# A two-layer gated attention and expert kernel: token list written in two parts, two input loads and the fallback's bias rows moved, the opening's softmax sums one piece later

## The diff under test

The list is written in two parts: counts, places and stores of the first 24 groups of tokens (tiles 0 to 5) in step 5, and of the last 8 in step 6, where the counts and places are worked out again. The load of the last tile's input in step 5 is issued ahead of that step's other loads, and the one in the half tile three weight loads sooner and ahead of the list loads. The bias rows are added to the fallback sums by VectorE, in place of two matmuls. The scores, norms and fallback terms of step 5 stand at other pieces, as do the norm's statistics of the half tile (9 for 8). In step 15, each softmax sum and the multiplication behind it stand a piece later, the last sum goes to the opening, the four value splits stand together in piece 15, and the opening's value products no longer wait for a free bank.

```diff
@@ -526,12 +526,13 @@
             if j == 11:
                 pool.wait_ge(piece_done, before + 10)
                 clear_values(pool)
-            if j >= 13:
-                normalise(0, 0, j - 13)
+            if j >= 14:
+                normalise(0, 0, j - 14)
 
         def opening():
             if final:
-                normalise(0, 0, SUB - 1)
+                for i in (2, 3):
+                    normalise(0, 0, i)
                 pool.wait_ge(rows_done, 3)
             else:
                 clear_keys(pool)
@@ -901,14 +902,15 @@
                 weights_lo(0, wq_hl)
             if 11 <= j < 11 + SUB:
                 softmax_shift(0, 0, 0, j - 11)
-            if j >= 12:
-                softmax_sum(0, 0, j - 12)
-            if j >= 14:
-                for k in range(2 * j - 28, 2 * j - 26):
+            if j == 15:
+                for k in range(KC):
                     values_lo(dve, k)
+            if j >= 13:
+                softmax_sum(0, 0, j - 13)
 
         def opening():
             if final:
+                softmax_sum(0, 0, SUB - 1)
                 for use in BEHIND:
                     if use[0] == VALUE:
                         add_bias_v(use[1])
@@ -1040,7 +1042,7 @@
         def open_use(kind, a):
             k = OPENING.index((kind, a))
             to = open_bank(kind, a)
-            if final and kind != XT and k > 1:
+            if final and kind in (KEY, XT_0, QT) and k > 1:
                 pe.wait_ge(free, k - 1)
             if kind == XT_0:
                 mm = turn_x(0, a, to)
@@ -1191,7 +1193,9 @@
     ALL_SCATTERED = 16 * (LIST // P)
     AHEAD, FAR_AHEAD, RING = 3, 8, 4
     LISTS_AFTER, EARLY = 15, 2
-    PLACED, PLANNED = 10, 20
+    EARLY_GROUPS = SUB * (NS - 1)
+    EARLY_PLACED, PLACED, PLANNED = 10, 20, 30
+    ALL_TERMS = 4 * NT + 2
     xv, ov, x2v = (m[0:TOK, :].rearrange("(t s p) d -> t p s d", s=SUB, p=P) for m in (x1, x1s, x2))
 
     stage = at("ml_stage", [P, RING, 1032], STAGE_AT)
@@ -1334,10 +1338,7 @@
         def next_x(s):
             if is_at(s, NS - 1):
                 return
-            sp.wait_ge(scored, SUB * (s + 1))
-            if is_at(s, NS - 2):
-                sp.dma_start(x, xv[NS]).then_inc(x_loaded, 16)
-                sp.wait_ge(scored, SUB * (s + 2))
+            sp.wait_ge(scored, SUB * (s + 2 if is_at(s, NS - 2) else s + 1))
             sp.dma_start(x, xv[s + 1]).then_inc(x_loaded, 16)
             if is_at(s, NS - 2):
                 sp.wait_ge(fall_terms, 4 * (s + 1))
@@ -1379,6 +1380,10 @@
                     sp.dma_start(x1s[NS * TILE:TOK, :].rearrange("(p r) d -> p (r d)", p=P),
                                  x1[NS * TILE:TOK, :].rearrange("(p r) d -> p (r d)", p=P)).then_inc(copied, 16)
                 else:
+                    if is_at(s, NS - 2):
+                        sp.wait_ge(scored, SUB * (s + 1))
+                        sp.wait_ge(turn_full, KC * s)
+                        sp.dma_start(x, xv[NS]).then_inc(x_loaded, 16)
                     shared_loads(s)
                     next_x(s)
                 if is_at(s, NS - 1):
@@ -1412,9 +1417,9 @@
                     if more:
                         sp.wait_ge(x_gathered, 64 * (s - NS + 1))
                         sp.dma_start(x_list[:, 0:groups(s + 1)], next_rows).then_inc(x_list_in, 16)
-                    else:
-                        sp.wait_ge(turn_full, KC * s)
-                        sp.dma_start(x, xv[NS]).then_inc(x_loaded, 16)
+                if j == LISTS_AFTER - 3 and not more:
+                    sp.wait_ge(turn_full, KC * s)
+                    sp.dma_start(x, xv[NS]).then_inc(x_loaded, 16)
         tiles_loop(sp, body)
 
     def late_store(sp):
@@ -1487,10 +1492,10 @@
         def split(s, j, streamed):
             split_lo(pool, s, j, streamed)
 
-        def first_lists():
-
-            pool.wait_ge(chain, PLACED)
-            for g in range(GROUPS):
+        def first_lists(placed, groups):
+
+            pool.wait_ge(chain, placed)
+            for g in groups:
                 pool.indirect_dma_start(
                     out=order, out_offset=bass.IndirectOffsetOnAxis(ap=place[:, g:g + 1], axis=0),
                     in_=token[:, g:g + 1], in_offset=None).then_inc(scattered, 16)
@@ -1500,6 +1505,7 @@
         pool.memset(upto[:, :], 1.0).then_inc(order_made, 1)
         pool.memset(ones[:, :], 1.0).then_inc(order_made, 1)
         pool.memset(zeros[:, :], 0.0).then_inc(order_made, 1)
+        pool.memset(is_second[:, :], 0.0).then_inc(order_made, 1)
         pool.iota(token[:, :], pattern=[[P, GROUPS]], base=0, channel_multiplier=1).then_inc(order_made, 1)
         pool.iota(first_half[:, :], pattern=[[TILE // HALF, NT]], base=0, channel_multiplier=0).then_inc(order_made, 1)
         pool.wait_ge(order_made, 2)
@@ -1520,8 +1526,10 @@
                     split(s + 1, j + FAR_AHEAD - CH, True)
                 if is_at(s, NS - 2) and j == 2:
                     norm_rstd(EXTRA)
+                if is_at(s, NS - 2) and j == 3:
+                    first_lists(EARLY_PLACED, range(EARLY_GROUPS))
                 if is_at(s, NS - 1) and j == 0:
-                    first_lists()
+                    first_lists(PLACED, range(EARLY_GROUPS, GROUPS))
                 if is_at(s, NS - 1) and j == 1:
                     pool.wait_ge(turn_full, KC * (NS - 1))
                     pool.wait_ge(scored, SUB * NT)
@@ -1581,7 +1589,7 @@
             for j in range(CH):
                 if is_at(s, NS - 2) and j == 4:
                     norm(EXTRA, NS)
-                if more and j == (13 if is_at(s, NS - 1) else 12 if is_at(s, NS - 2) else 11):
+                if more and j == (13 if is_at(s, NS - 1) else 11):
                     norm(next_norm(s, kind), s + 1)
                 act.wait_ge(hid_full, CH * s + j + 1)
                 if not (isinstance(s, int) and CH * s + j < 2):
@@ -1660,20 +1668,31 @@
             dve.scalar_tensor_tensor(out=to, in0=other[:, n, 0:D], scalar=relu_b1[:, n:n + 1], in1=to,
                                      op0=ALU.mult, op1=ALU.add).then_inc(fall_terms, 1)
 
+        def fall_biases():
+            dve.wait_ge(bias_in, 16)
+            dve.wait_ge(fall_terms, 4 * NT)
+            for e in range(2):
+                dve.tensor_tensor(fall_sum[0:3, e, :], fall_sum[0:3, e, :], bias3[:, :], ALU.add).then_inc(fall_terms, 1)
+
         def fall_rows():
             for e in range(2):
                 dve.wait_ge(fall_full, e + 1)
                 dve.tensor_scalar(fall_sum[:, e, :], turn_bank[e][:, :], gate[:, 2:3], None,
                                   ALU.mult).then_inc(fall_row, 1)
 
-        def places():
-            done = [0]
+        done = [0]
+
+        def places(to):
+
+            if done[0] == EARLY_PLACED:
+                dve.wait_ge(counted, 4)
+            else:
+                dve.wait_ge(counted, 2)
 
             def link(ins):
                 done[0] += 1
                 ins.then_inc(chain, 1)
                 dve.wait_ge(chain, done[0])
-            dve.wait_ge(counted, 2)
             link(dve.tensor_copy(totals[:, :], turn_bank[1][:, 0:GROUPS]))
             link(dve.tensor_tensor_scan(before[:, :], totals[:, :], zeros[:, :], 0.0, ALU.add, ALU.add))
             link(dve.tensor_tensor(rank[:, :], before[:, :], totals[:, :], ALU.subtract))
@@ -1684,7 +1703,9 @@
             link(dve.tensor_tensor(spot[:, :], spot[:, :], is_second[:, :], ALU.mult))
             link(dve.tensor_tensor(spot[:, :], spot[:, :], token_f[:, :], ALU.add))
             link(dve.tensor_tensor(spot[:, :], spot[:, :], rank[:, :], ALU.subtract))
-            link(dve.tensor_copy(place[:, :], spot[:, :]))
+            link(dve.tensor_copy(place[:, to], spot[:, to]))
+            if done[0] == EARLY_PLACED:
+                return
 
             of_second = before[0:1, GROUPS - 1:GROUPS]
             link(dve.tensor_copy(first_f[:, :], first_half[:, :]))
@@ -1701,10 +1722,10 @@
             link(dve.tensor_copy(start_i[:, :], start_f[:, :]))
             link(dve.tensor_copy(expert_i[:, :], expert_f[:, :]))
 
-        dve.wait_ge(order_made, 7)
+        dve.wait_ge(order_made, 8)
 
         SCORED_AT = {12: (0,), 13: (1,), 14: (2, 3)}
-        SCORED_BEHIND_EXTRA = {13: (0,), 14: (1, 2), 15: (3,)}
+        EXTRA_SCORED_AT = {5: (0, 1), 6: (2, 3)}
 
         def body(s, kind):
             n = groups(s) * P
@@ -1717,9 +1738,9 @@
                     norm_stats(EXTRA, NS, False, NS - 1)
                 if with_extra and j == 3:
                     norm_shift(EXTRA)
-                if more and j == (11 if is_at(s, NS - 1) else 10 if with_extra else 8):
+                if more and j == (11 if is_at(s, NS - 1) else 9 if with_extra or is_at(s, HALF_TILE) else 8):
                     norm_stats(next_norm(s, kind), s + 1, to_routed, loads)
-                if more and j == (12 if is_at(s, NS - 1) else 11 if with_extra else 10):
+                if more and j == (12 if is_at(s, NS - 1) else 10):
```

(34 more changed lines are left out.)

## The computation

```python
x = x + tanh(g_xattn[0]) * xattn0(layernorm(x), ctx, ...)
x = x + tanh(g_ffn[0])   * ffn0(layernorm(x), ...)
x = x + tanh(g_xattn[1]) * xattn1(layernorm(x), ctx, ...)
x = x + tanh(g_ffn[1])   * ffn1(layernorm(x), ...)

def ffn0(x, gate_w, w1, b1, w2, b2, sw1, sb1, sw2, sb2):   # x: 4096 x 512, two experts, hidden 2048
    top1 = argmax(softmax(x @ gate_w.T))
    masked = x[None] * one_hot(top1)                       # zero rows for the expert that is not chosen
    h = relu(einsum('end,edh->enh', masked, w1) + b1)
    routing = (einsum('enh,ehd->end', h, w2) + b2).sum(0)  # so the other expert adds relu(b1) @ w2 + b2
    return routing + relu(x @ sw1 + sb1) @ sw2 + sb2
```

## Where the time went without the edit

| what | value |
|---|---|
| median of three runs | 2194.42 us (2191.75 to 2194.46) |
| profiled execution: own time, span | 2195.79 us, 2194.1 us |
| busy: TensorE, VectorE, ScalarE, GpSimd | 2138.3, 1024.9, 918.3, 935.9 us |
| TensorE busy in 600 to 950 us | 344.31 of 350 us |
| TensorE busy in 950 to 1000 us | 46.07 of 50 us |
| TensorE busy in 1400 to 1800 us | 391.90 of 400 us |
| TensorE busy in 1800 to 1900 us | 95.75 of 100 us |
| TensorE's waits for `ml_h` in 840 to 1000 / 1400 to 1800 / 1800 to 1900 us | 3.9 / 7.2 (longest 6.9) / 2.0 us |
| a 128x512 matmul in the chain that ended last | 0.23 us; 0.43 us behind waits |
| an order store in that chain (L1494), with the issue behind it | 0.96 + 0.30 us |
| fallback sums on TensorE at 937 us: two L1817, two L1818 | 1.02 us, 1.12 us |

### Its profile

The page is one execution under the profiler, slowest core; times in us unless marked ns, Lnnn a source line. Parts: engine busy times, 40 slices in busy tenths (PEclk is TensorE's granted clock), DMA queues, the critical chain, the costliest instruction groups (busy, mean ns, idle before and its releaser), DMA issues.

```text
span 2194.1 us, 28859 instructions
## 1 busy us (share of the span) xinstructions
PE 2138.3 (97%) x10334; PEld 1787.4 (81%) x10334; DVE 1024.9 (47%) x1704; ACT 918.3 (42%) x1366; POOL 935.9 (43%) x810
## 2 busy tenths in 40 slices
PE   8999999999999999999999999999999899999995
PEld 7888888888888878878888888888888788888884
DVE  7888885323323234322222222222222235889887
ACT  5444544422222222244444444444444553455452
POOL 2322144200000000546566575665665841268785
PEclk9999999999999999999999999999999999999998
DMA  7132234212022021344444353453443651321312
GB/s 249 44 106 83 87 124 154 82 54 77 0 77 76 0 77 39 78 144 140 116 140 147 102 157 106 143 158 103 150 123 113 209 190 49 120 63 63 125 43 77
DMA packets 116095, 229.64 MB, mean 105 GB/s; under 512 B 36873, under 2 KB 37914, under 8 KB 115741
## 3 DMA queue, kind: packets, MB, share of 16 engines
q1 hardware_dynamic: 106828, 201.79, 29.6%
q0 software_dynamic: 9184, 26.76, 3.5%
HBM read 187.59 MB, written 40.93 MB: 104 GB/s over the span
## 4 chain that ended last, share of the span: by engine, by line
PE 82%; DVE 7%; POOL 4%; issue 3%; DMA 2%; ACT 1%; SPq 0%; POOLq 0%; DVEq 0%; ACTq 0%
PE bank L117 15%; PE bank L119 14%; PE bank L118 14%; PE pair L117 11%; PE pair L119 11%; PE pair L118 11%; PE bank L1140 2%; POOL order L1494 1%; PE pair L1774 1%; DVE a_mass L799 1%; POOL a_prob L469 1%; PE bank L1003 1%; DVE a_top L792 1%; DMA x_tiles<-x 1%; DVE a_res L853 1%
## 5 line engine op out<-in xcount | busy, mean ns | idle before, releaser
L1438 DVE TENSOR_TENSOR ml_h<-pair,ml_h 128x512 fp32r<-128x512 f32 (+1 forms) x272 | 183.5, 675 | 915.3 <-ACT pair L1590 914.8
L1590 ACT ACTIVATE ml_h<-pair,ml_b 128x512 fp32r<-128x512 f32 (+1 forms) x272 | 184.2, 677 | 846.3 <-PE pair L119 846.3
L117 PE MATMUL bank<-ml_w,ml_h 128*128 128x512 f32 x1056 | 417.1, 395 | 17.5 <-DVE ml_h L1438 17.5
L1430 POOL TENSOR_TENSOR ml_w<-ml_stage,ml_w 128x1024 fp32r<-128x1024 f32 x176 | 422.3, 2399 | 0.0
L117 PE MATMUL pair<-xt,ml_w 128*128 128x512 f32 (+1 forms) x1088 | 417.1, 383 | 0.1
L118 PE MATMUL pair<-xt,ml_w 128*128 128x512 f32 (+1 forms) x1088 | 417.0, 383 | 0.0
L119 PE MATMUL pair<-xt,ml_w 128*128 128x512 f32 (+1 forms) x1088 | 416.9, 383 | 0.0
L119 PE MATMUL bank<-ml_w,ml_h 128*128 128x512 f32 x1056 | 413.5, 392 | 0.0
L118 PE MATMUL bank<-ml_w,ml_h 128*128 128x512 f32 x1056 | 413.3, 391 | 0.0
L117 PEld LDWEIGHTS bank<-ml_w,ml_h 128*128 128x128 f32 x1056 | 199.6, 189 | 59.9 <-DVE ml_h L1438 19.2
L117 PEld LDWEIGHTS pair<-xt,ml_w 128*128 128x128 f32 x1088 | 205.0, 188 | 40.9 <-POOL ml_w L1430 0.5
(11 more groups left out here) (201 smaller groups left out, 3327.4 us busy)
## 6 DMA issues: line engine op xcount, KB each, us to landing
ml_stage<-w_all SPq DMA_DIRECT2D x176, 512.5 KB, 3.6
x_tiles<-x SPq DMA_DIRECT2D x23, 1024.0 KB, 6.6
a_res<-x SPq DMA_DIRECT2D x16, 1024.0 KB, 8.0
ml_other<-w_all SPq DMA_DIRECT2D x32, 256.5 KB, 5.9
ml_res<-x SPq DMA_DIRECT2D x8, 1024.0 KB, 5.6
x<-a_res SPq DMA_DIRECT2D x7, 1024.0 KB, 4.4
x1s<-ml_res SPq DMA_DIRECT2D x7, 1024.0 KB, 4.3
out<-a_res SPq DMA_DIRECT2D x7, 1024.0 KB, 4.5
```

Source lines behind the costliest of these rows:

```text
L117: pe.matmul(out, w[0], x[1], start=start, stop=False)
L1430: pool.tensor_tensor(w[:, 1], stage[:, ring, 0:2 * D], w[:, 0].bitcast(F32), ALU.subtract).then_inc(w_ready, 1)
L1438: dve.tensor_tensor(h_hl[:, j % 2, 1, 0:n], hid_bank[j % 2][:, 0:n], h_hl[:, j % 2, 0, 0:n].bitcast(F32), ALU.subtract).then_inc(hid_ready, 1)
L1590: last = act.activation(dst, hid_bank[j % 2][:, 0:n], ACT.Relu, bias=b1[:, j:j + 1])
```

## Expected

TensorE, busy 2138 of 2194 us, was taken to set the time; gains of 6 + 6 + 2.2 + 1.5 + 3 = 18.7 us gave 2176 us, with 2169, 2179 or, if not faster, 2194 as alternatives.

## Measured

Faster: a run takes 0.71% less time than it did.

The changed kernel takes 2177.84 us, the median of four runs (2176.05 to 2179.88), against 2193.67 us (2191.75 to 2194.46) for the kernel before beside it: a ratio of 0.9929, 95% interval 0.9912 to 0.9947, so 15.8 us faster. The profiled execution has a span of 2177.7 us against 2194.1.

The account below looks back on a forecast made before the run.

Parts of the forecast that it names:

- the half tile's wait: Largest wait, 6.9 us, on an input now loading well before; only 1.5 us credited, 2169 us total if it vanishes wholly.
- the opening of layer 1: Value splits and the second value product's wait: first query product 3 us sooner, not 6; total 2179 us if nothing.
- The early load and the list in two parts: Last tile's input about 10 us sooner, gather at 949 us 30 us sooner; each gives 6 us, waits plus clock.
- a wait before a transpose: A TensorE wait before a transpose goes, giving 1.3 us.
- the bias matmuls: Bias matmuls of the fallback sums, taken off TensorE, give 1.1 us.
- The early stores' cost in step 5: Two more counting matmuls on TensorE cost 0.2 us.
- The danger: 24 early stores hold GpSimd or VectorE, starve tile six and return 18 us, at 2194 us; same 0.04, slower 0.02.
- a wait of 2.0 us: In the opening, values splits (2.85 us for two) leave the piece whose wait on VectorE was 2.0 us.
- one of 2.2 us: In the opening, the second value product no longer waits 2.2 us.
- a removed wait gives about 2 us more: After each long TensorE wait some ten matmuls run at 0.43 us, not 0.23, so removal gains about 2 us extra.

## Review

### Why the prediction was right

The change makes the kernel 15.8 us faster, 0.72%, because two waits of TensorE in steps 5 and 6 of the expert block go: step 5 takes 90.45 us for 97.36, step 6 91.88 for 99.67, together 14.7 us. The forecast was 2176 us (2169 if the half tile's wait went wholly, 2179 if the opening of layer 1 gave nothing); 2177.84 was measured.

- **The early load and the list in two parts: right in mechanism; the size, 14.2 us for 14.7, partly by luck.** The forecast summed both waits, the half-clock matmuls behind them (0.43 us from start to start in place of 0.23), a wait before a transpose, and the bias matmuls taken off TensorE to 14.2 us. With the list alone written whole again, step 6 took 99.15 us with a wait of 5.3 us, through a chain of the last order store, the list's load, the gather and the statistics. With the load alone put back behind the others, a wait of 3.7 us came back in step 5, with half-clock matmuls behind it, 5.6 us together. Within the sum, two terms were too small and offset each other. The bias matmuls stood at 1.1 us, read from one of their two pairs; their going shortens TensorE's path by 2.5 us. The early stores' cost in step 5 stood at 0.2 us, for counting; it is 1.62. Counted from the step's start, the load is issued 6.5 us sooner and not 10, the gather 25 and not 30; both were enough. No run takes the bias matmuls or the moved scores back alone.
- **The danger was named in part.** The way to lose was that 24 stores in step 5 hold GpSimd or VectorE. They occupy GpSimd from 804 to 835 us, and nothing is seen to wait for it; they reach VectorE only through the loads beside them, which they slow: in that stretch the 1 MB input landed 12.6 us after issue with the stores and 5.6 without, the 256 KB fallback weights 14.1 and 3.6. VectorE then idles 5.4 us for such a load, and TensorE 0.9 of it. The cost in the changed kernel is small, 1.62 us in step 5: 1.1 us at that wait, with the slow first matmul behind it, and 0.45 us by which the counting matmuls delay what follows. It had little room left: with the last tile's input late as well, the second wait became 3.3 us and step 5 101.34 us. The Trainium skill, DMA: Bandwidth & Descriptors, section "Queues, rings and completion order", says that a DMA engine takes turns between its queues packet by packet; that a queue of small stores slows another queue's loads fits it, but the runs show the landing times only, not the turns.
- **The half tile: right in mechanism, and the point where a reader of the wait list alone goes wrong.** Its wait of 6.9 us was the largest, the load it hung on was moved ahead of it, and the forecast still credited 1.5 us, because the very next step on VectorE needs a power that GpSimd computes behind splits and gathers that run without a gap. Measured: 58.19 us for 58.83, and four traces of the same changed half tile range from 57.88 to 58.91, so the gain may be none; the wait came back as 5.8 us, released by that power. With only those two GpSimd instructions moved ahead of three splits the half tile took 53.06 us in place of 58.19. The forecast's mechanism is shown.
- **The opening of layer 1: about 3 us as forecast, once the clock is set aside, but only half by the path forecast.** The forecast took a wait of 2.0 us away with the value splits that leave its piece, and one of 2.2 us with the free bank that the second value product no longer waits for, and gave half of it back. The traces differ by 4.78 us there. With the opening alone put back, both waits returned and the stretch took 2.95 us more, without half-clock matmuls; the other 1.8 us are mostly half-clock matmuls that the kernel before happened to have behind the wait of 2.2 us. All of the gain lies ahead of the first value product, which comes 3.3 us sooner. By the traces, 1.4 us of that is the softmax sum that now stands behind the four value splits, and some 2 us are the splits themselves, which the forecast took at 2.85 us for two: all four take 3.6 us in the changed kernel and 5.9 before, where two of them stand beside multiplications on GpSimd and take 2.4 us each in place of 0.6. The wait of 2.2 us gave nothing: waits of 1.0 and 1.6 us before the transposes and the query product took its place. No run takes these parts of the opening apart.
- **What the sum left out: the clock's chance.** The terms measured add up to 20.1 us in the two traces, and the changed kernel's trace loses 3.56 us of it before its first changed instruction: the granted clock is 0.83 in 20 to 30 us and in 60 to 70 us, where it was 1.00 before. The forecast's "a removed wait gives about 2 us more" holds for the long waits: behind each of the ten of 3.3 to 6.9 us in the expert block, in five of the six traces, the matmuls ran at half clock. It does not hold for those of about 2 us: behind the same wait of 1.97 us, before the same matmuls, they came to be 0.43 us apart in the kernel before and stayed 0.23 us apart with the opening put back. The Trainium skill, TensorE: Matmul & The Clock Gate, Part 1, states that the count of half-rate matmuls at a kernel's start varies from run to run of the same kernel; the traces agree there: behind the same wait of 2.03 us at 20 us, in code that the change leaves alone, the granted clock was 1.00 in one and 0.83 in the other.

What stays open: how much of the 15.8 us is luck of that kind. The interval of the ratio allows 11.6 to 19.3 us. The six traces reach the end of the expert block's first step between 424.99 and 428.55 us, with the same code up to it but for one clearing of 0.12 us on GpSimd, so a spread of 3.6 us between single traces is not the change's.

### What to carry to other kernels

Before a removed wait is credited in full, look up in the trace what the waiting engine needs next and when that comes: where it comes from an engine that runs without gaps, the wait only moves. A serial chain of stores, list and gather can start on the part of its input that is known a step ahead, but the loads beside the small stores then need slack. Compare traces from mark to mark, with one mark ahead of the first changed instruction: what differs there is not the change's. And follow the half-clock matmuls to the next wait before pricing them: where the next product waits for another engine anyway, they cost nothing.

### What the runs showed of the hardware that was not expected

- A wait of about 2 us does or doesn't drop TensorE's clock: behind 1.97 us before the same matmuls, starts came to be 0.43 us apart in one trace and stayed 0.23 apart in another, and behind 2.23 us likewise. At the kernel's start, a wait of 2.03 us before layer 0's first query product was followed by a granted clock of 1.00 (the kernel before) and of 0.83 (after).
- 24 indirect stores of 128 four-byte entries each, issued some 1.3 us apart, left loads beside them two to four times slower: 12.6 us for 5.6 (1 MB), 14.1 for 3.6 (256 KB), once 16.5.
- VectorE's subtraction of two 128x512 tiles took 2.4 us beside a multiplication on GpSimd and 0.6 to 0.7 us without one (the value splits at 1860 and 1865 us in the kernel before).
